# Inverse norms as exp(-ln/2) on ScalarE, and operand splits on GpSimd, in an image-prompt cross-attention kernel

## The edit

The two GpSimd powers of each batch are replaced by two ScalarE operations, a logarithm and an exponential with a scale of -0.5 (`roots`), on all 40 columns at once; the floor of the norm moves behind them (`inverse_norms` on VectorE, a minimum). GpSimd now makes both halves of `x` and the high half of the context, which ScalarE and VectorE made before. `ip_scores` moves from step 0 of the next pass to step 8, `ip_exp` from step 1 to step 9, `ip_probs` from step 2 to the end of step 0, and GpSimd's order within a pass is changed. One table set with both functions is loaded on ScalarE at the start.

```diff
...
         def _(act):
             copy = nc.scalar.copy
+            nc.scalar.preload_act_table_set("natural_log_exp_and_others")
             act.dma_start(ident[:], ident_c).then_inc(consts_in, 16)
...
                 act.wait_ge(ip_v_mm, 1)
                 copy(vip[:, 0, :], scoresP[0][:, 0:C]).then_inc(vip_ready, 1)
+
+            def ip_root():
+                act.wait_ge(ip_floor, 1)
+                nc.scalar.activation(ipnorm[:], ipnorm[:], ACT.Ln).then_inc(ip_power, 1)
+                act.wait_ge(ip_power, 1)
+                nc.scalar.activation(ipnorm[:], ipnorm[:], ACT.Exp, scale=-0.5).then_inc(ip_power, 1)
...
                          ).then_inc(oT_done, 1)
-            def split_x(b):
-
-                if not is_batch(b):
-                    return
-                act.wait_ge(x_in[b % 2], 16 * (b // 2 + 1))
-                if b:
-                    act.wait_ge(*mm_of(Q2, b - 1))
-                copy(xhi[:], xT[b % 2][:]).then_inc(split_hi, 1)
-
-            def split_context(b):
-
-                if not is_batch(b):
-                    return
-                act.wait_ge(c_in[b % 2], 16 * (b // 2 + 1))
-                if b:
-                    act.wait_ge(*mm_of(VG, b - 1))
-                copy(chi[:, :, 0:T], cT[b % 2][:, :, 0:T]).then_inc(split_hi, 1)
+            def split_first():
+
+                act.wait_ge(x_in[0], 16)
+                copy(xhi[:], xT[0][:]).then_inc(x_high, 1)
+                act.wait_ge(c_in[0], 16)
+                copy(chi[:, :, 0:T], cT[0][:, :, 0:T]).then_inc(c_high, 1)
...
                                      ACT.Exp).then_inc(probT_ready, 1)
+            def roots(b):
+                if not is_batch(b):
+                    return
+                act.wait_ge(norm2c_done, b + 1)
+                nc.scalar.activation(norm2c[:], norm2c[:], ACT.Ln).then_inc(ln_done, 1)
+                act.wait_ge(ln_done, b + 1)
+                wait(act, rnorm_done, b)
+                nc.scalar.activation(root[:], norm2c[:], ACT.Exp, scale=-0.5).then_inc(root_done, 1)
+
             def ip_exp(b):
...
                         bank_piece(piece, b + off)
                     exp_unit(*unit(b, s + 1))
+                    if s == 8:
+                        roots(b - 1)
                     if s % HALF == HALF - 1:
...
                     if piece not in BEFORE_EXP:
                         bank_piece(piece, b + off)
-                    if s == 0:
-                        split_x(b + 2)
                     exp_transposed(*unit(b, s - 6))
-                    if s == 1:
-                        ip_exp(b - 2)
-                    if s == (1 if b == -2 else 8):
-                        split_context(b + 2)
+                    if s == 9:
+                        ip_exp(b - 1)
                     if b == -2 and s == 3:
...
                     if b == -1 and s == 1:
                         ip_values()
+                        ip_root()
                         split_wv_wo()
-                    if b == -1 and s == 3:
+                    if b == -1 and s == 2:
                         ip_spread()
...
                 dve.wait_ge(y_mm, UNITS * b + u + 1)
                 wait(dve, yp_done, UNITS * b + u)
-                if u in (0, FIRST[2]):
-                    wait(dve, norm2c_done, NORMS * (b - 2) + 1 + FIRST.index(u) // 2)
+                if u == 0:
+                    wait(dve, norm2c_done, b - 1)
                 for q in range(QB):
...
                 v.tensor_tensor(ipnlo[:], ipT, ipnhi[:].bitcast(f32), ALU.subtract).then_inc(ip_tables, 1)
-            def split_x(b):
-
-                if not is_batch(b):
-                    return
-                dve.wait_ge(split_hi, 2 * b + 1)
-                v.tensor_tensor(xlo[:], xT[b % 2][:], xhi[:].bitcast(f32), ALU.subtract).then_inc(x_split, 1)
-
-            def norms(b, part):
-
-                if not is_batch(b):
-                    return
-                dve.wait_ge(zlo_done, UNITS * b + NORM_POSITIONS[part])
-                l = some_heads(zlo[b % 2], part)[:, :, :, :, N_IP]
-                for q in range(QB):
-                    last = v.scalar_tensor_tensor(some_heads(floor2, part)[:, q], l[:, q], EPS * EPS, l[:, q],
-                                                  ALU.mult, ALU.mult)
-                last.then_inc(floor_done, 1)
+            def split_first_x():
+
+                dve.wait_ge(x_high, 1)
+                v.tensor_tensor(xlo[:], xT[0][:], xhi[:].bitcast(f32), ALU.subtract).then_inc(x_split, 1)
+
+            def norms(b):
+
+                if not is_batch(b):
+                    return
+                dve.wait_ge(yp_done, UNITS * (b + 1))
+                dve.wait_ge(zlo_done, UNITS * (b + 1))
+                v.tensor_scalar(norm2c[:], norm2[b % 2][:], TINY, None, ALU.max).then_inc(norm2c_done, 1)
                 wait(dve, on_done, b)
-                v.reciprocal(some_heads(rl, part), l).then_inc(rl_done, 1)
-                dve.wait_ge(floor_done, NORMS * b + part + 1)
-                wait(dve, rnorm_done, NORMS * (b - 1) + part + 1)
-                v.tensor_tensor(some_heads(norm2c, part), some_heads(norm2[b % 2], part),
-                                some_heads(floor2, part), ALU.max).then_inc(norm2c_done, 1)
+                v.reciprocal(rl[:], zlo[b % 2][:, :, N_IP]).then_inc(rl_done, 1)
+
+            def inverse_norms(b):
+
+                if not is_batch(b):
+                    return
+                dve.wait_ge(root_done, b + 1)
+                dve.wait_ge(rl_done, b + 1)
+                v.scalar_tensor_tensor(rnorm[:], rl[:], 1.0 / EPS, root[:], ALU.mult, ALU.min
+                                       ).then_inc(rnorm_done, 1)
...
                     evac_zlo(*unit(b, s - 8))
                     if s == 0:
-                        ip_scores(b - 2)
-                    if s == 1 and b > -2:
-                        split_x(b + 2)
+                        ip_probs(b - 2)
                     if s == 1 and b == -1:
+                        ip_norms()
+                        ip_diagonal()
                         split_wv_wo()
-                        ip_norms()
+                        ip_table()
                         set_max_columns()
-                        ip_table()
-                    if s == 3:
-                        norms(b - 1, 0)
                     if s == 7:
-                        norms(b - 1, 1)
+                        norms(b - 1)
+                    if s == 8:
+                        inverse_norms(b - 1)
+                        ip_scores(b - 1)
...
                                 rl[:].unsqueeze(2).broadcast_to([P, QB * H, DH]), ALU.mult).then_inc(on_done, 1)
-            def split_context(b):
-
-                if not is_batch(b):
-                    return
-                pool.wait_ge(split_hi, 2 * b + 2)
+            def split_x(b):
+
+                if not is_batch(b):
+                    return
+                pool.wait_ge(x_in[b % 2], 16 * (b // 2 + 1))
+                pool.wait_ge(*mm_of(Q2, b - 1))
+                g.tensor_copy(xhi[:], xT[b % 2][:]).then_inc(x_high, 1)
+                pool.wait_ge(x_high, b + 1)
+                g.tensor_tensor(xlo[:], xT[b % 2][:], xhi[:].bitcast(f32), ALU.subtract).then_inc(x_split, 1)
+
+            def high_context(b):
+
+                if not is_batch(b):
+                    return
+                pool.wait_ge(c_in[b % 2], 16 * (b // 2 + 1))
+                pool.wait_ge(*mm_of(VG, b - 1))
+                g.tensor_copy(chi[:, :, 0:T], cT[b % 2][:, :, 0:T]).then_inc(c_high, 1)
+
+            def low_context(b):
+
+                if not is_batch(b):
+                    return
+                pool.wait_ge(c_high, b + 1)
                 text = slice(0, T)
...
                 if b == 0:
                     pool.wait_ge(consts_in, N_CONSTS)
-                wait(pool, pip_done, b - 2)
                 g.tensor_tensor(klo[:], klo[:].bitcast(f32), khi[:].bitcast(f32), ALU.subtract).then_inc(k_low, 1)
...
                                 ).then_inc(vbd_ready, 1)
-            def inverse_norms(b, part):
-
-                if not is_batch(b):
-                    return
-                pool.wait_ge(norm2c_done, NORMS * b + part + 1)
-                wait(pool, cos_done, b)
-                r = some_heads(rnorm, part)
-                g.tensor_tensor(r, some_heads(norm2c, part),
-                                expo[:].unsqueeze(2).unsqueeze(3).broadcast_to(r.shape), ALU.pow
-                                ).then_inc(rnorm_done, 1)
-
             preset_scalars()
-            split_context(0)
+            low_context(0)
...
                     continue
                 low_q(b + 1, Q2)
+                if b == -1:
+                    k_blocks(0)
                 if b > -1:
+                    if is_batch(b - 2):
+                        pool.wait_ge(pip_done, b - 1)
+                split_x(b + 2)
+                if b == -1:
+                    ip_context(0)
```

(71 more changed lines are left out.)

## The program it belongs to

```python
q = heads(hidden_states @ W_q)
probs_t = softmax(q @ heads(text_ehs @ W_k).T * attn_scale)
text_out = probs_t @ heads(text_ehs @ W_v)
attn_scores = q @ heads(ip_ehs @ W_k_ip).T * attn_scale
qsem = _l2norm(probs_t @ text_ehs)        # x / max(|x|, 1e-12)
sem = qsem @ _l2norm(ip_ehs).T
probs_ip = softmax(attn_scores + 0.5 * sem) * spatial_mask
out = (text_out + probs_ip @ heads(ip_ehs @ W_v_ip)) @ W_out + b_out + x
```

## The kernel as it stood

| | before |
|---|---|
| median of three runs (lowest to highest) | 1004.73 us (1003.27 to 1007.23) |
| the profiled execution's own time | 1005.32 us |
| its span | 1003.5 us |
| PE busy | 894.0 us (89%) |
| DVE busy | 802.4 us (80%) |
| ACT busy | 749.1 us (75%) |
| POOL busy | 622.1 us (62%) |
| PE busy in 150 to 450, 450 to 750, 750 to 900 us | 281.59, 280.69, 140.87 us |
| PE busy in 0 to 25, 25 to 50, 50 to 75 us | 13.20, 7.98, 18.37 us |

### One profiled run, no edit

One profiled execution on the slowest core, in us unless ns is written; L12 is line 12 of the kernel. 1 busy time (PEld: TensorE's weight loads), 2 busy tenths in 40 slices (PEclk: granted clock), 3 DMA queues, 4 the chain that ended last, 5 costly groups with the idle time before them and its releaser, 6 DMA issues. The chain is left out here.

```text
span 1003.5 us, 24790 instructions
## 1 busy us (share of the span) xinstructions
PE 894.0 (89%) x6698; PEld 849.0 (85%) x6698; DVE 802.4 (80%) x4071; ACT 749.1 (75%) x2633; POOL 622.1 (62%) x551
## 2 busy tenths in 40 slices
PE   5379899999999999999999999999999999998994
PEld 4268888988889989888899898889899988898883
DVE  3537888888888888888888888888888888888882
ACT  3168877877888778778887887788778777887750
POOL 2236766676667666766666677667666766676451
PEclk9579999999999999999999999999999999999996
DMA  7334444444544444445444434544444445433210
GB/s 247 91 98 116 123 115 108 99 127 127 137 126 124 121 107 102 125 133 134 124 124 118 102 107 127 139 129 123 124 109 101 124 126 139 125 98 100 79 38 26
DMA packets 71258, 116.50 MB, mean 116 GB/s; under 512 B 15360, under 2 KB 45520, under 8 KB 71120
## 3 DMA queue, kind: packets, MB, share of 16 engines
q1 hardware_dynamic: 70592, 114.75, 42.4%
q10 hardware_dynamic: 528, 0.17, 0.1%
HBM read 41.79 MB, written 10.81 MB: 52 GB/s over the span
## 5 line engine op out<-in xcount | busy, mean ns | idle before, releaser
L661 ACT ACTIVATE prob<-scoresP,nm 128x116 f32<-128x116 f32 x1280 | 356.1, 374 | 0.0
L525 PE MATMUL yP<-rhs,probT 116*128 116x138 f32 x2560 | 353.8, 280 | 1.5 <-DVE zlo L846 1.4
L525 PEld LDWEIGHTS yP<-rhs,probT 116*128 116x128 f32 x2560 | 323.8, 189 | 3.9 <-issue 2.6
L835 DVE SCALAR_TENSOR_TENSOR yp<-yP,prob 128x116 f32<-128x116 f32 x1280 | 277.5, 272 | 35.2 <-PE yP L525 35.1
L1103 POOL TENSOR_TENSOR rnorm<-norm2c,expo 128x24 f32<-128x24 f32 x64 | 226.3, 3536 | 108.4 <-DVE norm2c L878 104.4
L677 ACT ACTIVATE probT<-stP 116x512 f32<-116x512 f32 x320 | 195.6, 611 | 57.1 <-PE stP L511 57.1
L802 DVE TENSOR_REDUCE nm<-scoresP 128x4 f32<-128x464 f32 x320 | 203.0, 635 | 41.2 <-PE scoresP L486 38.0
L511 PE MATMUL stP<-qs,ks 100*116 100x256 f32 x640 | 141.1, 302 | 17.3 <-ACT nmT L670 11.5
L486 PE MATMUL scoresP<-ks,qs 96*128 96x240 f32 x640 | 135.7, 293 | 5.7 <-ACT prob L661 4.2
L399 PE MATMUL sharedP<-xhi,Wqhi 128*128 128x256 f32 x288 | 86.2, 305 | 40.5 <-DVE y_both L945 31.1
L658 ACT COPY sip<-scoresP 128x16 f32<-128x16 f32 x320 | 57.1, 178 | 85.3 <-DVE nm L802 85.2
(11 more groups left out here) (131 smaller groups left out, 1852.5 us busy)
## 6 DMA issues: line engine op xcount, KB each, us to landing
xT<-in_xt SPq DMA_DIRECT2D x32, 384.0 KB, 3.3
qs<-qhi SPq DMA_DIRECT2D x128, 96.0 KB, 2.1
ks<-kdhi SPq DMA_DIRECT2D x128, 90.0 KB, 2.1
xn_both<-in_x SPq DMA_DIRECT2D x32, 320.0 KB, 4.6
out_y<-y_both SPq DMA_DIRECT2D x32, 320.0 KB, 2.3
qs<-qhi SPq DMA_DIRECT2D x128, 64.0 KB, 2.5
cT<-in_ctxt SPq DMA_DIRECT2D x32, 240.0 KB, 3.4
ks<-kdhi SPq DMA_DIRECT2D x128, 60.0 KB, 2.0
```

The lines of the kernel that those rows point to most:

```text
L525: last = mm(yP[u % 2][:, q, h * YW:(h + 1) * YW], probT[:, u % 2, h, q * P:(q + 1) * P], rhs[b % 2][:, PAIR_AT[u], h * ZW:h * ZW + YW], st ...
L661: last = nc.scalar.activation(prob[:, u, k, :], sc[:, k, 0:T], ACT.Exp, bias=nm[:, u // HALF, k // 2, k % 2, u % HALF:u % HALF + 1])
L835: last = v.scalar_tensor_tensor(yp[:, 2 * q + h, :], yP[u % 2][:, q, at:at + T], 1.0, prob[:, u, 2 * q + h, :], ALU.mult, ALU.mult, accum_ ...
```

## Forecast, written ahead of the run

TensorE was taken to set the pace in the plateau, idling mainly for VectorE's output copy. Sum: 1004.7 - 36 + 7 - 3 = about 973 us, stated as 976 because some waits would merely move; range 960 to 996.

## Timing with the edit

The kernel now needs 1.5% less time.

| | before | after |
|---|---|---|
| median (lowest to highest) | 1004.0 us (1003.12 to 1007.23) | 989.97 us (989.71 to 990.04) |
| ratio, 95% interval | | 0.9851 (0.9823 to 0.9878) |
| span of the profiled execution | 1003.5 us | 988.2 us |
| DVE, ACT, POOL busy | 802.4, 749.1, 622.1 us | 779.2, 720.5, 493.5 us |

A forecast was written before the change was run, and what follows sets the result against it.

The forecast's parts named there:

- The wait that was to go: Before the query projection, TensorE's wait for VectorE's output copy out of the shared bank: 1.15 us x 31 batches = 36 us.
- the new place of the scores: VectorE's step 8, said to have room before TensorE needs it; heavier step adds 0.1 to 0.3 us a batch.
- GpSimd as the late one: GpSimd makes x late by 2 us a batch, a longer wait, about 1030 us; chance of slower 0.07.
- The powers: GpSimd powers, 4.17 us for the wider: off the plateau's path; leaving start and tail's chain, perhaps 3 us.
- Start and tail: Before and after the plateau: the powers leave the start and the tail's chain, worth perhaps 3 us.
- The small waits for the low output tile: TensorE's waits in the plateau, 7.8 us, expected to stay.

## Review

### Why the prediction was right in direction and range, and wrong in its sum

The kernel got 14 us faster and not 29, because the image-prompt scores, put into step 8 of VectorE's pass, made a later row maximum late: TensorE lost 1.16 us a batch by it, of the 1.50 that it had won.

**The wait that was to go: right, with an incomplete reason.** The prediction said that TensorE's wait of 1.15 us a batch for the copy of the previous output would end, because the low half of x (0.95 us) and the image-prompt probabilities (1.24 us) leave VectorE's stretch ahead of it. It ended. The time between TensorE's score products of steps 2 and 3, in which the wait stood, fell from 4.66 to 3.29 us, by 1.37 us a batch, and with x gone another 0.13 us came from the step ahead: 1.50 us, 46 us over 31 batches, where the forecast had 36. With the work on x alone put back the kernel took 993.84 us, with the probabilities alone put back in step 2 it took 993.23 us, and in neither did TensorE wait for this copy between 150 and 900 us; with both back it took 1016.23 us and the time between steps 2 and 3 grew by 0.81 us, to 4.10. The 0.56 us that are left up to 4.66 point to a third piece that the prediction had not counted: the image-prompt scores, which left step 0. They took 2.3 us there, from 511.03 to 513.30 us in the timeline of before, of which their first operation took 1.20 us beside a GpSimd copy and takes 0.32 us now. That this piece gives the 0.56 us is argued; it was not moved alone.

**What the new place of the scores costs: wrong, and the main error.** The prediction let the scores go to step 8, "where VectorE has room before TensorE needs it", and allowed 0.1 to 0.3 us a batch, 3 to 10 us. It is 1.16 us a batch, 36 us over 31 batches. VectorE has room in step 8 by its own load, but the next row maximum stands behind the scores, and ScalarE's program puts the copy of the transposed maxima, for which TensorE waits in step 9, behind the exponentials that need this maximum. The prediction looked at what VectorE owes TensorE directly and not at what stands in order on ScalarE between them. With the scores one step later and GpSimd's divide moved out of the way, the kernel took 957.93 us, and the time between TensorE's score products of step 9 and of the next step 0 fell from 4.61 to 3.44 us, as it was before the change (3.45). With the high half of the context given back to ScalarE, which made one operation of the scores 0.79 us slower (1.11 in place of 0.32) beside a GpSimd subtraction, it rose to 5.23 us and the kernel took 1007.82 us. Both signs agree, so this cause is shown and not only argued. It is the main cause of the measured outcome: a batch won 1.50 us and gave 1.16 back, and so its usual period went from 28.83 to 28.49 us only.

**GpSimd as the late one: did not come.** The rival at 1030 us had x late by 2 us a batch. GpSimd's copy and subtraction took 0.82 and 1.82 us (the estimate was nearly 3 us for both), and x was ready at 508.41 in the timeline of after, 2.5 us before TensorE took it at 510.93. A chain over GpSimd did get late when the scores alone were moved to step 9: then the DMA queue waited 90.7 us for GpSimd's low part of the query, against 14.7, and the kernel took 986.78 us.

**The powers: right in the plateau.** The prediction held GpSimd's powers to be off the path from 150 to 900 us. Replaced alone in the kernel before, with ScalarE's operations in steps 4 and 8, the wait for the output copy stayed at 28.8 us in 25 waits and the kernel took 1015.68 us, slower by 0.40 us a batch of new waiting in step 4. What the fast roots are likely to give is the freedom to move the scores: the wider power took 4.17 us on GpSimd, ScalarE's two operations take 0.31 and 0.24 us for all 40 columns. No run moved the scores with the powers kept.

**Start and tail: mis-sized.** The prediction gave them 3 us; they are worth about 10. The start won 5.4 us, because the image-prompt table is ready sooner: with the old order of the start alone put back, TensorE waited 12.3 us for it in place of 1.8, and the kernel took 993.84 us. So it was the order and not the powers. The end won 4.9 us: the last batch's image-prompt scores start 61.2 us after the last key transpose, against 66.2 before (967.70 - 906.52 and 983.14 - 916.96). The powers have a part in this, as the prediction said: before, the scores waited 2.59 us for the last power, and from the norms to the scores 3.15 us passed, now 0.99. The rest is that the norms themselves start 2.8 us sooner, which is put down to the chain's earlier place in the pass and is argued. With the powers replaced alone the end of the kernel still took 86.3 us.

**The sum.** Forecast were 36 us won and 7 lost in the plateau, and 3 won at its ends. In the profiled executions it was 5.0 net over 26 periods and 10.3 ahead of and behind them; 3.9 us of the plateau's gain went in a few batches longer than usual. The small waits for the low output tile, which were to stay at 7.8 us, fell to 4.5. That 989.97 us lies in the range, 960 to 996, is luck in part: had start and end won only the 3 us that were forecast, the kernel would have taken about 997 us.

### What to carry to other kernels

Where engines run in fixed program order, the cost of moving work to another step isn't read from that engine's load there but from everything that stands behind the next result it owes, on the other engines' programs and in the DMA queue too; list those before calling a step free. When a wait ends and the time stays, time each step between two fixed marks of the bounding engine: the stretch that grew names the new place directly. And several pieces on one late chain should be undone singly and together, since here each alone looked worth 3 to 4 us and the two together were worth 26.

### What the runs showed of the hardware

Casts and operations with two inputs in SBUF on VectorE were held up by most of the GpSimd operations that ran beside them, about as long as these ran. The 20-column cast took 0.18 us alone and 1.05 us beside a GpSimd subtraction of 1.18 us, and ended 0.02 us after it (497.93 against 497.91); an operation of 160 columns with two inputs in SBUF took 0.32 us alone, 1.11 us beside the same subtraction. Row maxima read from PSUM kept their 0.63 us in every kernel. For these pairs this agrees with the Trainium skill, "SBUF — State Buffer", section "Who interferes with whom": VectorE operations with two SBUF inputs, or in a mode that uses both ports, share a port pair with GpSimd operations that read SBUF, and the later one blocks for the whole instruction.

Not every GpSimd operation did this. In the kernel before, the same cast and an operation with two SBUF inputs kept their 0.18 us while a power ran on GpSimd:

```profile
503.46 2.91 POOL L1103 TENSOR_TENSOR rnorm<-norm2c,expo 128x16 f32<-128x16 f32 x1 [3.00 <-DVE norm2c L878]
504.65 0.18 DVE L815 CAST nm_parts<-nm 128x20 fp32r<-128x20 f32 x1
...
505.95 0.18 DVE L821 TENSOR_TENSOR nm_parts<-nm,nm_parts 128x20 fp32r<-128x20 f32 x1
```

The power reads SBUF too, so for it the measurement goes against that section, and the measurement decides. Freeing GpSimd of the powers therefore didn't free VectorE: in the new order the casts met the context's subtraction and a product of the key blocks, and their mean rose from 0.32 to 0.98 us.

A late DMA could cost a batch more than the wait for it, by TensorE's clock. In the kernel after, one batch took 31.24 us in place of 28.49. TensorE waited 1.5 us for a DMA there, up to 205.56, and its granted clock then fell to its lower level of 1.2 GHz (0.50). The stretches, with busy time of PE, PEld, DVE, ACT and POOL, granted clock, and the DMA engines' share and rate:

```profile
204.00:206.00 2.00, 0.48 (x4) 0.44 (x4) 1.14 (x3) 0.83 (x3) 0.00 (x0) 0.99 0.52 130
206.00:208.00 2.00, 2.00 (x10) 1.96 (x9) 0.37 (x2) 1.66 (x6) 0.00 (x0) 0.50 0.42 102
208.00:210.00 2.00, 2.00 (x9) 1.78 (x8) 1.43 (x11) 0.00 (x0) 0.00 (x0) 0.65 0.29 69
210.00:212.00 2.00, 2.00 (x18) 1.95 (x16) 0.91 (x2) 1.17 (x7) 0.98 (x2) 1.00 0.23 58
```

TensorE is busy throughout from 206 to 210 us, but with about half the matmuls of the last stretch. Of the 2.75 us that this batch lost, 1.5 are the wait, and the other 1.2 are put down to the lower clock. Not every such wait did this: after one of 1.16 us, up to 664.23, the batch took 29.28 us, 0.8 more than usual. With the scores alone in step 9, where the waits for that DMA were longest (up to 3.1 us), two batches took 31.65 and 32.68 us against a usual 28.1; behind the wait in the first of them the granted clock was 0.53 from 429 to 431 us.
